# Split chunks of a graph layer handled whole (128x2048) in place of by halves (128x1024)

## The diff under test

A split chunk is rounded, subtracted and multiplied in one piece. The twelve slots of 4 KB for the rounded values become six of 8 KB (three of their own, three in retired cells). The constants of the schedule differ too: 81 splits for 86, `NEAR[1]` is 2 for 3 (one more streamed chunk and a piece in place of a kept chunk), the three cells retire at load (12, 11) for (10, 5), kept chunks are due one place later, and stores lag by 13 for 12. The diff is cut to its core.

```diff
-NEAR = (4, 3, 3, 3, 2, 3, 1, 3, 2, 3, 1, 1, 1, 2, 1, 0)
+NEAR = (4, 2, 3, 3, 2, 3, 1, 3, 2, 3, 1, 1, 1, 2, 1, 0)
-RETIRE_AT = (10, 5)
+RETIRE_AT = (12, 11)
-KEPT_DUE, KEPT_STEP = 7, 0
+KEPT_DUE, KEPT_STEP = 8, 0
-STORE_LAG = 12
+STORE_LAG = 13
-SPLITS = {5: 4, 6: 3, 7: 5, 8: 6, 9: 8, 10: 10, 11: 9, 12: 9, 13: 14, 14: 14, 15: 4}
+SPLITS = {5: 2, 6: 3, 7: 5, 8: 6, 9: 8, 10: 6, 11: 9, 12: 10, 13: 15, 14: 14, 15: 3}
-ACC_HALVES = 6
-HALVES_FROM = [2 * n + 1 for n in range(ACC_HALVES)] + [12] * H * RETIRED
+ACC_SLOTS = 3
+SLOTS_FROM = [B * n + 3 for n in range(ACC_SLOTS)] + [12] * RETIRED
...
+                _, slot, used = HIGH_AT[k, pos]
+                if used:
+                    empty = ("chunk", *used)
+                elif slot < ACC_SLOTS:
+                    empty = ("parts", B * slot + 3)
+                else:
+                    empty = freed(RETIRED_CELLS[slot - ACC_SLOTS][1])
+                high, low, done = ("high", k, pos), ("low", k, pos), ("chunk", k, pos)
+                task(high, "ACT", 1.95, [load, empty] + highs[-1:], at - 3)
+                task(low, "DVE", 2.35, [high] + lows[-1:] + summed, at - 2)
+                pe.append(task(done, "PE", 2.73, begin + [low]))
...
+            def split_high(k, pos):
                 wait_loaded(act, load_of(k, pos))
+                wait_slot_used(act, k, pos)
+                nc.scalar.activation(hi(HIGH_AT[k, pos][1])[:, :, :], chunk_in(k, pos)[:, :, :], ACT.Copy)\
+                    .then_inc(hi_ready, 1)
...
-                for h in range(H):
-                    z, at, _ = HALF_AT[k, pos, h]
-                    pe.wait_ge(lo_ready, z + 1)
+                z, at, _ = HIGH_AT[k, pos]
+                pe.wait_ge(lo_ready, z + 1)
+                for b in range(B):
...
-                nc.vector.tensor_tensor(lo_in(k, pos)[:, h * H:h * H + H, :], chunk[:, h * H:h * H + H, :],
-                                        hi(at).bitcast(F32), ALU.subtract)\
+                nc.vector.tensor_tensor(lo_in(k, pos)[:, :, :], chunk_in(k, pos)[:, :, :],
+                                        hi(at)[:, :, :].bitcast(F32), ALU.subtract).then_inc(lo_ready, 1)
```

More of the change, by code:

```diff
@@ L168, with high_places @@
 CELL_AT, RETIRED_CELLS = cell_places()
-def half_places():
-    places, inside = {}, [None] * len(HALVES_FROM)
+def high_places():
+    places, inside = {}, [None] * len(SLOTS_FROM)
     for k in range(FIRST_SPLIT, S):
         for pos in SPLIT_AT[k]:
-            for h in range(H):
[L177 to L180, removed]
+            free = [s for s in range(len(inside)) if SLOTS_FROM[s] <= k]
+            at = min(free, key=lambda s: places[inside[s]][0] if inside[s] else -1)
+            places[k, pos] = (len(places), at, inside[at])
+            inside[at] = (k, pos)
     return places
-HALF_AT = half_places()
+HIGH_AT = high_places()
 FOLDS = [(k, pos) for k in range(S) for pos in range(S) if not is_resident(k, pos)]
@@ L276, in plan @@
             if is_split(k, pos):
[L277 to L295, removed]
+                _, slot, used = HIGH_AT[k, pos]
[7 more added lines that the diff above has]
+                task(high, "ACT", 1.95, [load, empty] + highs[-1:], at - 3)
+                summed = [("pair", *load)] if ("pair", *load) in tasks else []
+                task(low, "DVE", 2.35, [high] + lows[-1:] + summed, at - 2)
+                highs.append(high)
+                lows.append(low)
+                pe.append(task(done, "PE", 2.73, begin + [low]))
+                if pos == SPLIT_AT[k][0]:
+                    task(("small", k), "DVE", 0.65, [("scale", k)], at - 3)
+                    tasks[done][2].append(("small", k))
             else:
@@ L433, in gnn_layernorm @@
                 pass
-        hi_acc = [sb(f"hi{s}", [P, H, C], F32R) for s in range(ACC_HALVES)]
+        hi_acc = [sb(f"hi{s}", [P, B, C], F32R) for s in range(ACC_SLOTS)]
         def hi(slot):
[L438 to L441, removed]
+            return hi_acc[slot] if slot < ACC_SLOTS else cell_lo[RETIRED_CELLS[slot - ACC_SLOTS][0]]
         def row_acc(r):
@@ L479, in gnn_layernorm @@
         chunk_multiplied = sem("chunk_multiplied")
-        half_multiplied = sem("half_multiplied")
         chunk_folded = sem("chunk_folded")
@@ L535, in wait_cell_used, with wait_slot_used @@
                 engine.wait_ge(pair_done, SUM_AT[load] + 1)
[L537 to L546, removed]
+        def wait_slot_used(engine, k, pos):
+            _, at, before = HIGH_AT[k, pos]
+            if before is not None:
+                engine.wait_ge(chunk_multiplied, multiplied(*before))
+            elif at < ACC_SLOTS:
+                engine.wait_ge(row_parts_ready, B * at + 4)
             else:
-                engine.wait_ge(half_multiplied, HALF_AT[before][0] // H + 1)
+                wait_cell_used(engine, RETIRED_CELLS[at - ACC_SLOTS][1])
         block = ctx.enter_context(nc.Block())
@@ L652, in scale_support @@
                     .then_inc(s_hi_ready, 1)
-            def split_high(k, pos, h):
-                chunk = chunk_in(k, pos)
+            def split_high(k, pos):
                 wait_loaded(act, load_of(k, pos))
-                wait_half_used(act, k, pos, h)
-                nc.scalar.activation(hi(HALF_AT[k, pos, h][1]),
-                                     chunk[:, h * H:h * H + H, :], ACT.Copy).then_inc(hi_ready, 1)
+                wait_slot_used(act, k, pos)
+                nc.scalar.activation(hi(HIGH_AT[k, pos][1])[:, :, :], chunk_in(k, pos)[:, :, :], ACT.Copy)\
+                    .then_inc(hi_ready, 1)
             def copy_resident(p):
@@ L746, in multiply_split @@
             def multiply_split(k, pos, target, begin, end):
-                for h in range(H):
-                    z, at, _ = HALF_AT[k, pos, h]
-                    if h == 0 and pos == SPLIT_AT[k][0]:
-                        pe.wait_ge(s_lo_ready, k - FIRST_SPLIT + 1)
-                    pe.wait_ge(lo_ready, z + 1)
-                    if h == H - 1 and k == LAST and pos >= 1:
-                        turn(pos - 1)
[L754 to L762, removed]
+                z, at, _ = HIGH_AT[k, pos]
+                if pos == SPLIT_AT[k][0]:
+                    pe.wait_ge(s_lo_ready, k - FIRST_SPLIT + 1)
+                pe.wait_ge(lo_ready, z + 1)
+                for b in range(B):
+                    if b == B // 2 and k == LAST and pos >= 1:
+                        turn(pos - 1)
+                    nc.tensor.matmul(target, s_hi[:, k % 2, b, :], hi(at)[:, b, :],
+                                     start=begin and b == 0, stop=False)
+                    nc.tensor.matmul(target, s_lo[:, k % 2, b, :], hi(at)[:, b, :],
+                                     start=False, stop=False)
+                    ins = nc.tensor.matmul(target, s_hi[:, k % 2, b, :], lo_in(k, pos)[:, b, :],
+                                           start=False, stop=end and b == B - 1)
+                ins.then_inc(chunk_multiplied, 1)
             prepare(0)
@@ L848, in split_low_support, with split_low @@
                     .then_inc(s_lo_ready, 1)
-            def split_low(k, pos, h):
-                z, at, _ = HALF_AT[k, pos, h]
-                chunk = chunk_in(k, pos)
+            def split_low(k, pos):
+                z, at, _ = HIGH_AT[k, pos]
                 if is_summed(k, pos):
@@ L855, in split_low @@
                 dve.wait_ge(hi_ready, z + 1)
-                nc.vector.tensor_tensor(lo_in(k, pos)[:, h * H:h * H + H, :], chunk[:, h * H:h * H + H, :],
-                                        hi(at).bitcast(F32), ALU.subtract)\
-                    .then_inc(lo_ready, 1)
+                nc.vector.tensor_tensor(lo_in(k, pos)[:, :, :], chunk_in(k, pos)[:, :, :],
+                                        hi(at)[:, :, :].bitcast(F32), ALU.subtract).then_inc(lo_ready, 1)
             def finish_degree(r):
```

## What the kernel has to compute

```python
# x: 8192 x 128, adj: 8192 x 8192 (float32), weight: 128 x 128
degree  = jnp.sum(adj, axis=1)
d_is    = degree ** (-0.5)
out     = (d_is[:, None] * adj * d_is[None, :]) @ (x @ weight)
x       = layernorm(x + out, axis=-1)
```

## The kernel as it stood

| | |
|---|---|
| time, median of 3 runs | 970.08 us (970.03 to 971.67) |
| profiled execution: its own time / span | 970.11 / 968.2 us |
| TensorE busy | 883.8 us (91%) |
| VectorE busy | 773.9 us (80%) |
| ScalarE busy | 396.6 us (41%) |
| DMA moved | 372.89 MB, mean 385 GB/s |
| mean granted TensorE clock | 0.975 |
| low, half a chunk (L856), x130 and x42 | 1218 ns each |
| high, half a chunk (L658), x130 and x42 | 1055 and 1056 ns each |

### Its profile

How to read it: one execution, slowest core, us unless ns; L and a number is a source line. 1 busy time by engine, 2 the same in 40 slices (tenths; PEclk the granted TensorE clock), 3 DMA queues, 4 the chain that set the end, 5 groups by cost and what they waited for, 6 DMA issues and landing times.

```text
span 968.2 us, 8841 instructions
## 1 busy us (share of the span) xinstructions
PE 883.8 (91%) x2712; PEld 495.0 (51%) x2712; DVE 773.9 (80%) x1108; ACT 396.6 (41%) x550; POOL 47.0 (5%) x40
## 2 busy tenths in 40 slices
PE   0088898798999899999999999999999999999995
PEld 0033343343444344555555555666666666878652
DVE  5767487587685786979798898989898989888686
ACT  1223412413324134360534435554637345764454
POOL 0000000000000000000000000000000000000132
PEclk9998898899899899999999999999999999999998
DMA  9999999999999999999999999999999999988832
GB/s 373 422 421 420 422 420 421 422 421 406 421 388 420 421 385 414 419 421 420 422 421 421 421 421 420 420 415 365 391 418 375 381 355 331 383 320 347 312 132 78
DMA packets 54766, 372.89 MB, mean 385 GB/s; under 512 B 6080, under 2 KB 6208, under 8 KB 10304
## 3 DMA queue, kind: packets, MB, share of 16 engines
q1 hardware_dynamic: 54720, 372.33, 95.0%
HBM read 368.12 MB, written 4.19 MB: 385 GB/s over the span
## 4 chain that ended last, share of the span: by engine, by line
PE 52%; DVE 3%; DMA 1%; issue 1%; ACT 0%; POOL 0%; ACTq 0%; DVEq 0%
PE prod L742 16%; PE resident L742 11%; PE prod L756 5%; PE prod L758 5%; PE prod L760 5%; PE resident L756 3%; PE resident L758 3%; PE resident L760 3%; DMA cell<-adj_t 1%; PE prod L714 1%; PE prod L720 1%; DVE cell_lo L856 1%; PE resident L732 1%; DVE row_acc_new L883 0%; DVE stats L889 0%
## 5 line engine op out<-in xcount | busy, mean ns | idle before, releaser
L742 PE MATMUL prod<-cell,scaled 128*128 128x512 f32 x824 | 378.6, 610 | 19.7 <-DMA cell<-adj_t 14.4
L636 ACT ACTIVATE cell<-cell 128x2048 f32<-128x2048 f32 (+2 forms) x116 | 159.5, 1376 | 279.6 <-DMA cell<-adj_far 279.5
L742 PEld LDWEIGHTS prod<-cell,scaled 128*128 128x128 f32 x824 | 159.9, 196 | 214.2 <-issue 203.5
L742 PE MATMUL resident<-cell,scaled 128*128 128x512 f32 x536 | 247.8, 609 | 10.6 <-DMA cell<-adj_t 10.6
L812 DVE TENSOR_TENSOR pair_sum<-cell 128x1024 f32<-128x1024 f32 x176 | 214.8, 1221 | 49.6 <-DMA cell<-adj_t 45.2
L658 ACT ACTIVATE hi<-cell 128x1024 fp32r<-128x1024 f32 x130 | 132.9, 1055 | 175.7 <-PE prod L760 73.2
L742 PEld LDWEIGHTS resident<-cell,scaled 128*128 128x128 f32 x536 | 103.2, 195 | 131.4 <-issue 116.2
L856 DVE TENSOR_TENSOR cell_lo<-cell,hi 128x1024 fp32r<-128x1024 f32 x130 | 154.9, 1218 | 8.4 <-ACT hi L658 8.4
L841 DVE TENSOR_TENSOR out_acc<-prod,out_acc 128x512 f32<-128x512 f32 x140 | 96.0, 688 | 53.7 <-PE prod L742 37.9
L820 DVE TENSOR_TENSOR quad_sum<-pair_sum 128x512 f32<-128x512 f32 x160 | 110.8, 693 | 17.2 <-DVE row_acc_old L799 0.9
L760 PE MATMUL prod<-cell_lo,s_hi 128*128 128x512 f32 x228 | 89.4, 392 | 0.0
(11 more groups left out here) (52 smaller groups left out, 543.8 us busy)
## 6 DMA issues: line engine op xcount, KB each, us to landing
cell<-adj_t SPq DMA_DIRECT2D x263, 1024.0 KB, 13.7
cell<-adj_far SPq DMA_DIRECT2D x80, 1024.0 KB, 15.0
xt<-x_t SPq DMA_DIRECT2D x16, 256.0 KB, 9.8
cell<-x_n SPq DMA_DIRECT2D x4, 1024.0 KB, 4.8
out<-cell SPq DMA_DIRECT2D x16, 256.0 KB, 2.0
w_sb<-weight SPq DMA_DIRECT2D x1, 64.0 KB, 1.9
```

The source lines that it names most:

```text
L636: nc.scalar.activation(part, part, ACT.Copy, accum_out=far_parts[:, first_b + n, group:group + 1])\
L742: ins = nc.tensor.matmul(target, scaled[:, k % 2, b, :], chunk[:, b, :], start=begin and b == 0, stop=end and b == B - 1)
```

## Timing with the edit

Slower: a run takes 0.61% more time than it did.

The changed kernel takes 977.09 us (median of 4 runs, 976.79 to 977.5) against 970.87 us before on the same occasions: ratio 1.0061, 95% interval 1.0048 to 1.0073, slower by 6.2 us. The forecast was 969.8 us with a range up to 974.5 us.

What follows compares the result with a forecast made beforehand. DMA was taken to bound the kernel up to about 360 us, TensorE after that. Lost splits +3.3 us, a vanished wait -3.6 us and the rest even or nothing gave -0.3 us: 969.8 us, range 965.5 to 974.5 us.

Steps and rivals of the forecast that it cites:

- That TensorE bounds the later part: After about 360 us TensorE is busy nearly throughout, so the change pays only through its own work and few remaining waits.
- The work of the lost splits, +3.3 us: TensorE's work grows: five splits fewer at 0.65 us each cost 3.3 us.
- The wait of 3.6 us that was to vanish near 650 us, -3.6 us: TensorE's wait for the scaled support, near 650 us, goes with later retirement and fewer splits in step 10: -3.6 us.
- That whole-chunk operations count for nothing, as VectorE and ScalarE don't hold TensorE up: VectorE and ScalarE have 91 fewer instructions each, but neither holds TensorE up in the full stretches: counted as nothing.
- The added load and the kept loads, taken as even: In the DMA-filled stage, one added 1 MB load (some 2.5 us) is offset by an earlier free cell and kept loads.
- The strongest way to a slower time: Added load delays early steps 2.5 us; step 12 wait returns 3.6 us: 975.9 at most, 973 likelier; slower by over 0.2%: 0.33.

## Looking back

### Why the prediction was wrong

**The main cause.** The change makes the kernel slower by 6.2 us because TensorE, which sets the pace from about 360 us on, gets more work and more waits. With 80 split chunks in place of 86 it is busy for 577.9 us from step 5 on, where two traces of before have 573.2 and 573.8 us. From 360 to 960 us it waits 5.1 us, where those two have 1.1 and 2.2 us. Steps 0 to 4 are shorter by 0.9 to 2.2 us, and no run shows why. It isn't the whole-chunk operation by itself: by halves, with the same constants and the same 80 splits, the kernel took 976.62 us, ratio 1.0059, against 1.0061 for the change. With only the splits cut to 80, by halves, it took 977.41 us.

**That TensorE bounds the later part** held. TensorE was busy without a gap from 420 to 480 us before, and six splits fewer in steps 13 and 14, with the order kept, cost 4.1 us.

**The work of the lost splits, +3.3 us,** was of the right kind and too small. It was reckoned for five splits; the list of positions holds one chunk twice, so that 80 are made, and six cost 6 x 0.65 = 3.9 us. The price of a split stands: 0.65 us by the chain of waits, where a plain chunk takes 3.43 us and a split one 2.78 us, and 0.69 us when six were taken from steps 13 and 14. When six were taken from steps 5 and 10 the time rose by only 2.0 us. TensorE's busy time from step 5 on rose in full there too, to 577.7 us, but steps 0 to 4 took 377.2 us, where before they took 379.0 and 380.3 us; why they did is open.

**The wait of 3.6 us that was to vanish near 650 us, -3.6 us,** is the step that failed first. It had been joined from two views: a total of the waits over the span, which has no times in it, and a chain that passes through the scaled support (a row block of x @ weight times its d_is, which ScalarE makes for each step) at 650 us. Asked for by time, the wait lies between 40 and 60 us, in step 0, where the change does nothing; it is 3.6 us after too. Near 650 us TensorE waited 0.3 us. From 360 to 960 us the old kernel waited 1.1 us in all, so there was next to nothing to win, and without this term the same sum gives 973.4 us. The later retirement of the three cells, by 2.4 steps and not by almost two, had no such wait to do away with.

**That whole-chunk operations count for nothing, as VectorE and ScalarE don't hold TensorE up,** failed as well. Their busy time fell by 20.7 and 23.1 us, and by halves with the same constants and splits the kernel is as fast. What counts is when a result that TensorE needs comes. A whole chunk needs 1.9 us of rounding and then 2.3 us of subtracting before its first product, and a fold behind it waits out the 2.3 us: the changed kernel's largest waits, 1.8 us near 639 us and 1.1 us near 920 us, were of these two kinds. How much of this comes out depends on the number of splits. With 86, whole chunks alone took 985.5 us, 14.6 us over before, with waits of 13.9 us from 360 to 960 us. The changed kernel with 86 splits took 986.0 us, 9 us more than with its 80; ScalarE waited up to 4.91 us there for one of step 10's two slots. So the smaller number of splits, a loss by TensorE's work, is what makes whole chunks bearable in this kernel.

The Trainium skill, page "Perfetto Trace Analysis", section "Optimizing Scalar/DVE Operations", says that larger, grouped operations can improve throughput if the engine is saturated, and that breaking instructions up may let work finish sooner where ScalarE or VectorE aren't saturated but leave other engines waiting. The runs with 86 splits agree with the second (985.5 us whole, 970.8 us by halves); those with 80 show no such gain (977.1 us whole, 976.6 us by halves).

**That a new schedule is neutral** was never said, but the sum took it so. The order of VectorE's and ScalarE's work comes from a plan with written durations, and every change of constants makes another order. Six splits taken out with the order kept cost 2.0 us; 80 splits by halves with a new plan cost 6.6 us, with 6.5 us of waits in the same stretch where the kept order had 1.7 us. The two don't leave out quite the same chunks, so the 4 to 5 us for the order are a near figure. Moving five entries of the changed kernel's order did away with four of its waits, but others came up, and the time was not measurably lower (ratio 1.0058 against 1.0061). How the changed kernel's waits divide between its order, its constants and its whole chunks is therefore shown only in part.

**The added load and the kept loads, taken as even,** came out about so: steps 0 to 4 took 378.1 us after, 379.0 and 380.3 us in two traces of before. From 360 to 960 us TensorE waits 1.0 us for loads, where it did not before, and as long by halves with the same constants.

**The strongest way to a slower time** named the right side, but for an early delay by the load and a wait in step 12. Its likelier figure was 973 us and its most 975.9 us, both under what was measured; it had no waits from a new order in it.

### What to carry to other kernels

Place a wait in time before you count on its going: a total over the span and a chain that passes by the same operation can belong to different stages. Where one engine is busy without a gap, work taken off the others need not be worth anything (here it was not), and a longer operation on them is a risk, by the time until its first result and by what stands behind it in their fixed order. When constants that steer a planned order change along with an operation, test the operation at both sets of constants, and the constants with the order kept, before either is given the credit or the blame.

### What the runs showed of the hardware

Joining two operations of half size saves a fixed part: on VectorE 2 x 1218 - 2285 = 151 ns, on ScalarE 2 x 1055 - 1912 = 198 ns. The Trainium skill, page "VectorE: DVE Perf Modes", section "The TRN2 errata — SBUF-src ops pay a fixed extra latency per instruction", gives (N + 151) / 0.96 ns for a float32 tensor_tensor addition, which makes 2291 and 1224 ns for these two sizes; the subtractions in the trace agree within half a per cent.

TensorE's clock fell to the lower of its two levels (1.2 GHz for 2.4) behind some waits. In the run of whole chunks alone TensorE stood for 3.9 us ahead of 673.36 us, in step 10; right behind it the granted clock, the third column from the end, was 0.50:

```profile
674.26:677.68 3.42, 3.42 (x10) 2.63 (x9) 1.15 (x1) 1.54 (x3) 0.00 (x0) 0.50 0.21 89
```

The split products started 0.43 us apart in this stretch and 0.23 us apart ahead of the wait, so the wait cost more than its own length. The length of the wait alone does not tell. In the changed kernel with 86 splits the granted clock was 0.57 from 376 to 380 us, behind a wait of 1.9 us for a load:

```profile
376.00:380.00 4.00, 4.00 (x7) 1.69 (x6) 3.79 (x5) 1.77 (x5) 1.61 (x1) 0.57 1.02 426
```

By halves with 80 splits the granted clock was 1.00 from 430 to 460 us, around a wait of 2.1 us.
